# Second layer of a two-layer convolution: activation beside the image, residual by TensorE, output by ScalarE, a third DMA pair

## The diff under test

The tile `image` grows by eight rows ahead of the image E. The activation is written to Y, which begins at the first of these rows, so it lies eight rows ahead of the image rows at the same place and overwrites only image rows no longer read. The copies into `resid` go away. TensorE opens each convolution group in PSUM with the image rows times an identity matrix (`residual`), the nine taps accumulate on it, and ScalarE adds the bias and writes to one of two `stage` buffers, from which it is stored. Taps 6 and 7 become a third pair that a DMA sums, and GpSimd adds the three sums and product 8. In layer 0 the tile `x_last` moves into the eight rows. The diff:

```diff
--- before.py
+++ after.py
@@ -67,12 +67,13 @@
 
 SF_HI, SF_MID, SF_LO = slice(0, 3), slice(3, 5), slice(5, 6)
 CF_HI, CF_MID, CF_LO = slice(1, 6, 2), slice(2, 5, 2), slice(0, 1)
-DMA_PAIRS = ((0, 1), (2, 3))
+DMA_PAIRS = ((0, 1), (2, 3), (6, 7))
 CHAIN = (4, 5)
-POOL_TAPS = (6, 8, 7)
-POOL_STEPS = 5
-FREED_AT = {0: 1, 2: 2, 6: 3, 8: 4, 7: 5}
-RSLOTS = 4
+LAST_TAP = 8
+POOL_STEPS = 4
+FREED_AT = {0: 1, 2: 2, 8: 3, 6: 4}
+LEAD = 8
+OSLOTS = 2
 LAG = 3
 SLOPE = 0.1
 STD_SPATIAL = 1.4142135623730951 / 3
@@ -115,7 +116,9 @@
             return ctx.enter_context(nc.semaphore(name))
 
 
-        E = sb("image", [128, ER, EW])
+        image = sb("image", [128, LEAD + ER, EW])
+        E, Y = image[:, LEAD:LEAD + ER, :], image[:, 0:ROWS + 2, :]
+        x_last = image[:, 0:LEAD, :].rearrange("p r w -> p (r w)")[:, 0:XB]
         l0c = sb("l0c", [128, L0_N])
         l1c = sb("l1c", [128, L1_N])
         mlpc = sb("mlpc", [128, MLP_N])
@@ -151,7 +154,7 @@
         eps_c, scratch_c, bs_c = columns(89, 1), columns(90, 1), columns(91, 1)
 
 
-        work = sb("work", [128, 16000])
+        work = sb("work", [128, 13984])
         at = 0
 
         def carve(n):
@@ -163,7 +166,6 @@
         xt_sb = carve(TILES * 128).rearrange("p (j s c) -> p j s c", j=TILES, s=2)
         band_f = carve(NBAND_BUF * 1024)
         band = band_f.rearrange("p (n g k o) -> p n g k o", n=NBAND_BUF, g=NG, k=2)
-        x_last = carve(XB)
         a_sb = carve(512)
         r_sb = carve(2 * 512).rearrange("p (n f) -> p n f", n=2)
         blurred = carve(2 * 512).rearrange("p (n f) -> p n f", n=2)
@@ -176,9 +178,9 @@
         res_pix = [carve(NV) for _ in range(2)]
 
         at = 0
-        resid = carve(RSLOTS * 1024).rearrange("p (n s f) -> p n s f", n=RSLOTS, s=2)
+        stage = carve(OSLOTS * 1024).rearrange("p (n s f) -> p n s f", n=OSLOTS, s=2)
         total = carve(2 * 1024).rearrange("p (n f) -> p n f", n=2)
-        prod = {t: carve(1024) for t in (0, 1, 2, 3) + POOL_TAPS}
+        prod = {t: carve(1024) for t in range(TAPS) if t not in CHAIN}
         sf_st = carve(2 * 512)[0:FROWS, :].bitcast(BF16).rearrange("p (n f) -> p n f", n=2)
         f4 = carve(512)
         fq = carve(16 * FR)
@@ -237,10 +239,9 @@
             sem(n) for n in ("f_hi", "f_res", "f_mid", "f_lo", "f_turned", "f_split"))
         spread_ready, prod_done, chain_done, pool_done, y_done, y_edge = (
             sem(n) for n in ("spread_ready", "prod_done", "chain_done", "pool_done", "y_done", "y_edge"))
-        conv_ready, out_done = sem("conv_ready"), sem("out_done")
+        conv_ready, out_done, resid_read = sem("conv_ready"), sem("out_done"), sem("resid_read")
         added = [sem(f"added{k}") for k in range(len(DMA_PAIRS))]
-        resid_in = [sem(f"resid_in{j}") for j in range(RSLOTS)]
-        stored = [sem(f"stored{j}") for j in range(RSLOTS)]
+        stored = [sem(f"stored{j}") for j in range(OSLOTS)]
 
         block = ctx.enter_context(nc.Block())
 
@@ -351,30 +352,15 @@
             sp.dma_start(E[0:C, ROWS + 2:ROWS + 4, 1:1 + W], E[C:2 * C, 2:4, 1:1 + W]).then_inc(halo_in, 16)
             sp.dma_start(E[C:2 * C, 0:2, 1:1 + W], E[0:C, ROWS:ROWS + 2, 1:1 + W]).then_inc(halo_in, 16)
 
-            def keep_residual(b):
-
-                for row in range(SR * b + 2 if b else 0, SR * b + SR + 2):
-                    wait_normalised(sp, row)
-                for s in range(2):
-                    for h in range(2):
-                        r0 = SR * b + 2 + 2 * h
-                        sp.dma_start(resid[C * h:C * h + C, b % RSLOTS, s, :].rearrange("p (r w) -> p r w", w=W),
-                                     E[C * s:C * s + C, r0:r0 + 2, 1:1 + W]).then_inc(resid_in[b % RSLOTS], 16)
-
             out_rows = out.rearrange("c (s r) w -> c s r w", s=2)
-            for b in range(RSLOTS):
-                keep_residual(b)
             for b in range(NB):
                 sp.wait_ge(out_done, b + 1)
                 for h in range(2):
                     r0 = SR * b + 2 * h
                     sp.dma_start(out_rows[:, :, r0:r0 + 2, :].rearrange("c s r w -> c s (r w)"),
-                                 resid[C * h:C * h + C, b % RSLOTS]).then_inc(stored[b % RSLOTS], 16)
-                if b + RSLOTS < NB:
-                    sp.wait_ge(stored[b % RSLOTS], 32 * (b // RSLOTS + 1))
-                    keep_residual(b + RSLOTS)
-            for j in range(RSLOTS):
-                sp.wait_ge(stored[j], 32 * (NB // RSLOTS))
+                                 stage[C * h:C * h + C, b % OSLOTS]).then_inc(stored[b % OSLOTS], 16)
+            for j in range(OSLOTS):
+                sp.wait_ge(stored[j], 32 * (NB // OSLOTS))
 
 
         @block.tensor
@@ -517,11 +503,23 @@
                                    sf_st[:, i % 2, 512 * k:512 * k + 512], start=True, stop=True)
                 mm.then_inc(spread_ready, 1)
 
+            def residual(b):
+
+                if b:
+                    pe.wait_ge(out_done, b)
+                for row in range(SR * b + 2, SR * b + SR + 2):
+                    wait_normalised(pe, row)
+                for s in range(2):
+                    for h in range(2):
+                        r0 = SR * b + 2 + 2 * h
+                        mm = pe.matmul(conv_ps[C * h:C * h + C, s, :], ident32_sb[C * s:C * s + C, C * s:C * s + C],
+                                       E[C * s:C * s + C, r0:r0 + 2, 1:1 + W], start=True, stop=False)
+                mm.then_inc(resid_read, 1)
+
             def conv_tap(b, t):
 
                 if t == 0:
-                    if b:
-                        pe.wait_ge(out_done, b)
+                    residual(b)
                     pe.wait_ge(y_done, b + 2)
                     if b + 1 == NB:
                         pe.wait_ge(y_edge, 1)
@@ -530,8 +528,8 @@
                     for h in range(2):
                         r0 = SR * b + 2 * h + dy
                         mm = pe.matmul(conv_ps[C * h:C * h + C, s, :], wconv_sb[C * s:C * s + C, t, :],
-                                       E[C * s:C * s + C, r0:r0 + 2, dx:dx + W],
-                                       start=(t == 0), stop=(t == TAPS - 1))
+                                       Y[C * s:C * s + C, r0:r0 + 2, dx:dx + W],
+                                       start=False, stop=(t == TAPS - 1))
                 if t == TAPS - 1:
                     mm.then_inc(conv_ready, 1)
 
@@ -715,20 +713,27 @@
             def leaky(i):
 
                 act.wait_ge(pool_done, POOL_STEPS * i + POOL_STEPS)
-                if i < NB:
-                    act.wait_ge(resid_in[i % RSLOTS], 64 * (i // RSLOTS + 1))
+                if i >= 2:
+                    act.wait_ge(resid_read, i - 1)
                 n = rows_of(i)
                 summed = total[:, i % 2, 0:256 * n].rearrange("p (r w) -> p r w", w=W)
                 for s in range(2):
                     lo, hi = (1 if (i, s) == (0, 0) else 0), (n - 1 if (i, s) == (NS - 1, 1) else n)
                     if 0 < i < NS - 1:
                         if s == 0:
-                            op = act.activation(E[:, SR * i:SR * i + n, 1:1 + W], summed, ACT.Prelu, alpha=SLOPE)
+                            op = act.activation(Y[:, SR * i:SR * i + n, 1:1 + W], summed, ACT.Prelu, alpha=SLOPE)
                     else:
-                        op = act.activation(E[C * s:C * s + C, SR * i + lo:SR * i + hi, 1:1 + W],
+                        op = act.activation(Y[C * s:C * s + C, SR * i + lo:SR * i + hi, 1:1 + W],
                                             summed[C * s:C * s + C, lo:hi], ACT.Prelu, alpha=SLOPE)
                 op.then_inc(y_done, 1)
 
+
+            def final(b):
+
+                act.wait_ge(conv_ready, b + 1)
+                if b >= OSLOTS:
+                    act.wait_ge(stored[b % OSLOTS], 32 * (b // OSLOTS))
+                act.activation(stage[:, b % OSLOTS], conv_ps, ACT.Identity, bias=bconv_c).then_inc(out_done, 1)
 
             act.dma_start(mlpc[:, :], mlp).then_inc(mlp_in, 16)
             act.dma_start(l0c[:, :], l0_const).then_inc(l0c_in, 16)
@@ -792,7 +797,11 @@
                     filt_epsilon(f)
                 if i + 1 < NS:
                     stack_keep(i + 1)
+                if i >= LAG:
+                    final(i - LAG)
             leaky(NS - 1)
+            for b in range(NS - LAG, NB):
+                final(b)
 
 
         @block.vector
@@ -1035,13 +1044,6 @@
                 dve.wait_ge(prod_done, u + 1)
                 a = total[:, i % 2, 0:n]
                 dve.tensor_tensor(a, spread_ps[u % 2][:, 0:n], a, ALU.add).then_inc(chain_done, 1)
-
-            def final(b):
-
-                dve.wait_ge(conv_ready, b + 1)
-                rows_out = resid[:, b % RSLOTS].rearrange("p s f -> p (s f)")
-                dve.scalar_tensor_tensor(rows_out, conv_ps.rearrange("p s f -> p (s f)"), bconv_c, rows_out,
-                                         ALU.add, ALU.add).then_inc(out_done, 1)
 
             dve.wait_ge(mlp_in, 16)
```

(33 more changed lines are left out.)

## The computation

```python
def forward0(x, gauss_kernel, w1, b1, w2, b2):          # layer 0, x is (8, 64, 256, 256), K = 9, r = 4
    h = relu(einsum('bchw,co->bohw', x, w1) + b1)
    ks = relu(einsum('bohw,o->bhw', h, w2[:, 0]) + b2[0]) * 20.0 + 1.0
    sigma = ks / 3.0
    wgt = exp(-gauss_kernel / (2.0 * sigma[..., None, None] ** 2))
    wgt = wgt / sum(wgt, axis=(-2, -1))                  # 81 weights for each pixel
    low_freq = sum over (u, v) of xp[:, :, u:u + H, v:v + W] * wgt[..., u, v]
    enhanced = x + low_freq
    return (enhanced - mean_hw(enhanced)) / sqrt(var_hw(enhanced) + 1e-5)

def forward1(x, Ws, bs, W1, b1, W2, b2, std_ch, Wc, bc):  # layer 1, K = 3
    sf = einsum('bchw,kc->bkhw', x, Ws) + bs              # 9 spatial filters for each pixel
    sf = (sf - mean_k(sf)) / (std_k(sf) + 1e-10) * STD_SPATIAL
    cf = relu(mean_hw(x) @ W1.T + b1) @ W2.T + b2         # 9 channel filters for each channel
    cf = (cf - mean_t(cf)) / (std_t(cf) + 1e-10) * std_ch
    out = zeros
    for t in range(9):
        u, v = t // 3, t % 3
        out = out + xp[:, :, u:u + H, v:v + W] * cf[:, :, t] * sf[:, t]
    out = where(out >= 0, out, 0.1 * out)
    out = conv3x3(out, Wc) + bc
    return x + out
```

## Baseline

| what | value |
|---|---|
| runs | 940.33, 940.42, 941.99 us; median 940.42 us |
| profiled execution, slowest core (core 1) | span 939.4 us |
| cores | 928.2 to 939.4 us |
| TensorE matmul busy | 804.0 us (86%) |
| VectorE busy | 798.2 us (85%) |
| GpSimd busy | 728.0 us (77%) |
| ScalarE busy | 429.4 us (46%) |

### One profiled run, no edit

How to read it: one execution, slowest core, us unless ns; L and a number is a source line. 1 busy time by engine, 2 the same in 40 slices (tenths; PEclk the granted TensorE clock), 3 DMA queues, 4 the chain that set the end, 5 groups by cost and what they waited for, 6 DMA issues and landing times.

```text
span 939.4 us, 18538 instructions; the slowest of 8 cores (928.2 to 939.4 us)
## 1 busy us (share of the span) xinstructions
PE 804.0 (86%) x7234; PEld 418.1 (45%) x7234; DVE 798.2 (85%) x1082; ACT 429.4 (46%) x873; POOL 728.0 (77%) x449
## 2 busy tenths in 40 slices
PE   4788888888888886647799999999999999999986
PEld 4676777777777775612222223222232222222322
DVE  3789898888888899769799989999998989999971
ACT  0657777777777778622332323232323323231210
POOL 2357777777777777627988898989898888989891
PEclk9787888888898898855699999999999999999999
DMA  8533333323333122044366766667675767667652
GB/s 203 173 92 92 93 92 92 92 92 93 92 92 93 48 59 59 14 101 90 59 120 126 145 138 132 138 141 149 134 152 122 155 128 142 143 140 149 131 113 68
DMA packets 46401, 105.40 MB, mean 112 GB/s; under 512 B 5757, under 2 KB 22654, under 8 KB 44394
## 3 DMA queue, kind: packets, MB, share of 16 engines
q1 hardware_dynamic: 36522, 69.87, 28.5%
q0 software_dynamic: 9504, 34.08, 20.2%
q10 hardware_dynamic: 288, 0.27, 0.1%
HBM read 36.31 MB, written 16.78 MB: 57 GB/s over the span
## 4 chain that ended last, share of the span: by engine, by line
PE 31%; DVE 22%; POOL 19%; DMA 13%; issue 10%; ACT 4%; SPq 0%; DVEq 0%; POOLq 0%; ACTq 0%
POOL work L1282 13%; DMA work<-work 12%; PE bank L532 11%; PE bank L449 6%; PE bank L516 5%; POOL work L1275 5%; PE bank L393 5%; DVE work L877 3%; DVE work L855 3%; DVE work L840 2%; DVE work L1029 2%; DVE work L886 2%; DVE work L814 2%; PE bank L414 2%; DMA image<-in_x 1%
## 5 line engine op out<-in xcount | busy, mean ns | idle before, releaser
L1029 DVE TENSOR_TENSOR work<-bank,image 128x1024 f32<-128x1024 f32 (+1 forms) x264 | 311.6, 1203 | 46.1 <-PE bank L516 32.1
L532 PE MATMUL bank<-image,l1c 64*64 64x512 f32 x2304 | 291.6, 609 | 6.2 <-DVE work L1043 6.0
L1282 POOL TENSOR_TENSOR work<-work 128x1024 f32<-128x1024 f32 (+1 forms) x99 | 258.9, 2615 | 5.0
L516 PE MATMUL bank<-work,sel_sf 108*128 108x512 bf16 x585 | 175.0, 403 | 25.1 <-ACT work L713 15.5
L1275 POOL TENSOR_TENSOR work<-work 128x1024 f32<-128x1024 f32 (+1 forms) x66 | 158.9, 2408 | 42.7 <-DMA work<-work 38.3
L449 PE MATMUL bank<-work 128*64 128x128 f32 (+1 forms) x2304 | 166.0, 298 | 24.6 <-ACT work L648 23.6
L648 ACT ACTIVATE work<-work 128x1024 f32<-128x1024 f32 x128 | 134.5, 1051 | 71.8 <-DVE work L877 70.3
L449 PEld LDWEIGHTS bank<-work 128*64 128x64 f32 x2304 | 139.3, 157 | 38.8 <-ACT work L648 29.0
L726 ACT ACTIVATE image<-work 128x1024 f32<-128x1024 f32 x31 | 32.8, 1059 | 244.8 <-POOL work L1282 244.8
L516 PEld LDWEIGHTS bank<-work,sel_sf 108*128 108x128 bf16 x585 | 41.6, 99 | 207.2 <-issue 63.6
L532 PEld LDWEIGHTS bank<-image,l1c 64*64 64x64 f32 x2304 | 70.8, 133 | 134.5 <-issue 117.5
(11 more groups left out here) (118 smaller groups left out, 890.7 us busy)
## 6 DMA issues: line engine op xcount, KB each, us to landing
work<-work POOLq DMA_DIRECT2D x64, 512.0 KB, 6.4
work<-image SPq DMA_DIRECT2D x128, 128.0 KB, 5.5
out<-work SPq DMA_DIRECT2D x64, 256.0 KB, 3.3
image<-in_x SPq DMA_DIRECT2D x14, 1024.0 KB, 5.8
work<-in_xt SPq DMA_DIRECT2D x51, 256.0 KB, 3.5
work<-in_xt SPq DMA_DIRECT2D x17, 288.0 KB, 4.0
image<-in_x SPq DMA_DIRECT2D x4, 256.0 KB, 6.9
work<-in_x SPq DMA_DIRECT2D x1, 1024.0 KB, 6.1
```

The costliest lines, as they stand in the source:

```text
L516: mm = pe.matmul(spread_ps[u % 2][:, 512 * k:512 * k + 512], sel_sf_sb[:, t, :], sf_st[:, i % 2, 512 * k:512 * k + 512], start=True, stop= ...
L532: mm = pe.matmul(conv_ps[C * h:C * h + C, s, :], wconv_sb[C * s:C * s + C, t, :], E[C * s:C * s + C, r0:r0 + 2, dx:dx + W], start=(t == 0) ...
L1029: dve.tensor_tensor(dst.rearrange("p (r w) -> p r w", w=W), spread.rearrange("p (r w) -> p r w", w=W), E[:, r0:r0 + rows_of(i), dx:dx + W] ...
L1282: pool.tensor_tensor(a, a, prod[POOL_TAPS[k]][:, 0:n], ALU.add).then_inc(pool_done, 1)
```

## On the chip

The edit cost 1.3% of the run time.

The kernel with the change took 953.33 us, median of 5 runs (the fastest 951.20), against 940.34 us for the kernel before, median of 5. The ratio is 1.0129, 95% interval 1.0111 to 1.0147: slower by 1.3%, or 13.0 us by the medians. One of the five runs, 989.63 us, fell into the chip's disturbed state: the ratio leaves it out, the medians of this text are of all runs, and since the median of the other four runs is 952.66 us, a difference of two medians is good to about 1 us. The profiled execution took 951.99 us, with a span of 950.2 us on its slowest core, core 5.

What follows compares the result with a forecast made beforehand. The prediction took TensorE to bound the second layer's steady part; 30 us for identity matmuls - 8 recovered idle + 4 ScalarE output - 4 first steps = 22 us slower, so 962 us, range 950 to 973.

Steps and rivals of the forecast that it cites:

- TensorE bounds the steady part: Second layer's steady part: TensorE has nothing to spare, working about 14.5 us of a 15.0 us step.
- The price of the identity matmul: On TensorE, four more fp32 matmuls per block, priced as one convolution tap: 0.94 us a block, 30 us more.
- TensorE idles 0.4 us a step and half of it comes back, 8 us: TensorE's idle time, mostly waiting for ScalarE's filter stack copy: half may be recovered, say 8 us less.
- these 8 us come from fewer additions on GpSimd: An activation no longer held up by GpSimd's last additions starts earlier and may recover 8 us of TensorE's idle time.
- ScalarE's output operation, behind its copy of the filter stack, holds up the identity matmul and costs 4 us: ScalarE's output operation, some 1.1 us, stands behind its filter stack copy; the identity matmul waits for it: 4 us more.
- the first three steps, which have no convolution, follow GpSimd and save 1.4 us each, 4 us: First three steps, without convolution, should follow GpSimd: some 1.4 us less each, 4 us less in all.
- the two wrong terms of 4 us: 4 us more for the identity matmul's wait on ScalarE's output operation, and 4 us less for the first three steps.

## Afterwards

### Why the prediction was right, and where its steps were wrong

**The main cause.** The change puts four more fp32 matmuls per block on TensorE, which was already the engine with the least room, busy for 97.45 and 95.02 us of two stretches of 100 us. With these matmuls alone left out, the changed kernel took 925.22 us instead of 953.33: they cost 28.1 us, 0.88 us a block, and without them it is 1.6% faster than the kernel before. Everything else in the change gives back about 15 us (940.34 - 925.22), and the net is the 13 us that were lost.

**TensorE bounds the steady part: right.** After the change it is busy for 99.3 and 99.4 us of 100, a step takes 15.59 us instead of 15.13, and 28 such steps make 12.9 us, against 13.0 us by the medians.

**The price of the identity matmul, 0.94 us a block and 30 us in all: right within 2 us.** It was taken as one convolution tap, half of the 1.88 us that two taps take in the chain, and leaving it out gave 28.1 us. Multiplying by an identity cost what multiplying by weights does: 614 against 602 ns for one matmul record. The Trainium skill, TensorEngine Tiling (Array Packing), section Available Configurations, lists 64x64 as a configuration of four tiles. The trace fits this: sixteen records of about 602 ns each follow one another in 1.88 us, so several run at once.

**That TensorE idles 0.4 us a step and half of it comes back, 8 us: the right place, mis-sized.** The windows it was read from give 7.5 us in 13.3 steps, nearly 0.6 us a step, and half of 0.4 us in 32 steps would be 6.4 us. Over 480 to 900 us TensorE was idle for 420 - 406.67 = 13.3 us before and 2.9 us after, so 10.4 us came back there, most of the idle time. Behind that stretch the longest wait for the output operation shrank from 3.3 to 1.2 us.

**That these 8 us come from fewer additions on GpSimd, which let the activation start earlier: the wrong source.** They were credited to the third DMA pair. Alone in the kernel before, it gave nothing, 940.67 us: with the copies in place it took the DMA engines from 69% to 85% busy, and GpSimd's wait for the sums grew from 36.7 to 79.2 us. Taking it out of the kernel after changed nothing either, 953.64 us: with it and without it TensorE was busy for 417.1 of 420 us and set the step. What paid was a part of the change to which the prediction gave no term: the SBUF copies of the residual rows. With only those left out (and with them the addition of the residual) the kernel before took 931.49 us, 9 us less; the output operation, which then adds the bias alone, got no shorter, 1284 ns against 1258. That the forecast's 8 us lie near these 9 is luck. In the kernel before no engine had waited for a copy. But the accumulating DMAs landed after 6.4 us beside them and after 4.9 us without them; GpSimd waited 36.7 us for those sums and then 1.0 us; its last addition, the activation and the copy of the filter stack behind it came earlier, and TensorE's wait for that copy fell from 11.6 to 2.5 us. The Trainium skill, DMA: Bandwidth & Descriptors, section Issuing engines are not separate DMA queues, says that DMAs of the scalar, sync and gpsimd engines run on the same 16 DMA engines and interleave. The runs agree: SyncE's copies added 1.5 us to the landing of GpSimd's sums, 31%, while a packet of those sums took only 6% longer.

**That ScalarE's output operation, behind its copy of the filter stack, holds up the identity matmul and costs 4 us: wrong sign.** With the output operation put back on VectorE the changed kernel took 956.69 us, so the move gained about 3 us. The identity matmul is issued behind the spread of two filters, 1.04 us that cover ScalarE's 1.11 us almost entirely.

**That the first three steps, which have no convolution, follow GpSimd and save 1.4 us each, 4 us: wrong.** No row gave the 1.4 us. From the first copy of the filter stack to the fourth it took 43.64 us before and 43.07 us after, 0.6 us less. GpSimd had little to do with them: in these 43 to 44 us VectorE is the busiest, 37.23 us before and 37.07 us after, against GpSimd's 31.75 and 29.21, and TensorE's granted clock is only 0.58 and 0.54, near the lower of its two levels (1.2 of 2.4 GHz). Ahead of it, from 400 us on, TensorE was busy for 5.8 of 18 us before and 4.8 of 16 us after, at 0.50.

**Sum.** 30 - 8 + 4 - 4 = 22 us was forecast. Measured, it is 28 for the matmuls, less about 9 for the copies and about 6 for the rest. The 6 is what separates 931.49 from 925.22 us, two kernels without copies and without the identity matmul that differ in the output's engine, the third pair and the place of the activation. The run with the output put back on VectorE gives about 3 of them to the output's move; how the others divide was not tried. This split is of separate runs. In the forecast the two wrong terms of 4 us cancelled each other, and no term stood for the gain of the output's move. So 953 lies below the forecast of 962, inside the range from 950 to 973.

### What to carry to other kernels

Price work that moves to another engine in the place where it lands: more idle time on VectorE or GpSimd was worth nothing where TensorE filled the step, and the identity matmul cost a full convolution tap there. Treat every DMA, also one that nobody waits for, as a term: here the copies delayed the sums on which GpSimd waited, and leaving them out gave 9 us, where taking two additions from GpSimd gave none. The third DMA sum in place of two additions helped in neither kernel: in one the DMA engines had too little room for it, in the other TensorE set the step.

### What the runs showed of the hardware that was not expected

- SBUF copies of 128 KB, 128 of them in 64 x 2 rows of 1 KB each, raised the landing of 512 KB accumulating DMAs from 4.9 to 6.4 us. With copies and a third sum the DMA engines were 85% busy from 480 to 900 us and the sums landed after 6.0 us; without copies three sums a step landed after 4.5 us.
- The fp32 identity matmul was no cheaper than one with full weights: 614 ns against 602 ns for one, 0.88 us a block by the run without it.
